# Latent attention on one core: copies of sums, transposes of maxima and place counts moved by one slot, scores 21 units ahead instead of 20

## The chip, the cores and the metric

The kernel runs on one core of a Trainium2 chip. The metric is the device time of the whole program in microseconds, the median of repeated executions. Before the change it is 3272.31 us (3 runs, 3271.25 to 3276.04).

## The reference

The program is a chain of four layers on x of shape (8, 512, 256), each followed by a residual sum and a layer norm: softmax attention with rotary positions, a quantized feed-forward, decaying linear attention, and a latent attention whose output is routed to two of eight experts. The change touches only the attention of the last layer:

```
Q = (hs @ q_w + q_b).reshape(B, S, H, HD)       # H = 16 heads, only KPH = 8 columns of each head are used
K = (hs @ k_w + k_b).reshape(B, S, H, KPH)
V = (hs @ v_w + v_b).reshape(B, S, H, KPH)
attn = softmax(Q[..., :KPH] @ K^T / sqrt(KPH))  # per head, 512 x 512
ao   = (attn @ V).reshape(B, S, H * KPH)
mla_out = concat(ao, 0) @ o_w + o_b
probs = softmax(mla_out @ router_w + router_b); top 2 of 8 experts, their weights normed
```

What follows (the experts' products, and the sum over both experts of a token) lies in the next stage, which starts when this one has ended.

## The kernel before, in words

Each layer is a block of its own, with one instruction stream for each engine and semaphores between them. `latent_attention` (from line 1418) handles one batch of 512 tokens per pass of a hardware loop.

The 16 heads are four quads (a = 0 to 3), the 512 keys four tiles (t = 0 to 3), and a quad has four heads (s). That makes 64 units (a, t, s), in this order, and for each unit TensorE does two products of 128x512. The first is the score product S (line 1660, into one of the three banks of `ps_s`), of which VectorE takes the maximum of each row, M (line 1807). When all 16 maxima of a quad are there, VectorE splits them into two parts, NH and NL (lines 1812 and 1816, into `mrow`), TensorE transposes them, TM (line 1665, four transposes), and VectorE adds them to the queries, QM (line 1822, `shifted`). The second product is then the shifted score ST (line 1672, into `ps_t`), whose exponentials X ScalarE takes (line 1918, into `pt`). When the four heads of a tile have their exponentials, TensorE forms the weighted sums A (line 1682, in two halves, into the single bank `ps_a`). After the last A of a quad ScalarE copies the sums out, OT (line 1923, `ot`), and the first A of the next quad waits for that copy, since `ps_a` is one bank.

Around these units stand the steps that occur once for a batch. For the batch to come: the transposes T of x (line 1640), the projections Y and V, and the moves of the projections into `stack` and `pad` by DMA, which SP issues (lines 1587 to 1596). For the batch that ends: the transposes BT and CT of the sums (RI and AO on VectorE between them), the output product (MT, MO), the router (RL, RT, and some 22 small VectorE operations from LG to W2), the place counts POS (lines 1713 to 1716, ten small products over the one-hot choices OH of line 1768), and with them the places PT to PI (lines 1773 to 1778), by which GpSimd scatters the rows (line 1982).

All of this is in a table of 64 slots (the code calls them gaps), filled by `put(slot, engine, step)`; each engine does the steps of slot 0, then those of slot 1, and so on, strictly in this order, and the loop goes round once for each batch. A step put with `ahead=True` belongs to the next batch; a prologue does those steps once before the loop, and an epilogue does only the others after it. In slot g TensorE does the shifted product ST of unit g + ROT (ROT = 30) and the score product S of unit g + ROT + LEAD, modulo 64. LEAD, 20 before, is how many units the scores run ahead of the shifted scores. Steps that share a slot keep the order in which they were put.

```
ROT, LEAD, ROUND = 30, 20, 16 * QUADS
m, n = (g + ROT + LEAD) % ROUND, (g + ROT) % ROUND
put(g, "tensor", ("S", *unit(m)), ...); put(g, "vector", ("M", *unit(m)), ...)
put(g, "tensor", ("ST", *unit(n)), ...); put(g, "scalar", ("X", *unit(n)), ...)
```

A score product waits for the maximum that last read its bank of `ps_s`. Unit n uses bank n % 3. Since 64 is no multiple of 3, unit 0 uses the bank of unit 63, the one directly before it; every other unit has at least two units between. The small products share two banks of `ps_m` in turn, in the order in which they stand in the table (`misc`, `bank`), and each waits until the step before it in its bank has been read (`emptied`). Before the change POS and the transposes T.0 share one bank, TM.2 and T.1 the other.

Of the kernel before, what the change touches and what calls it, by code (L numbers as in the profile page):

```python
# [1410 lines left out]
QUADS = MH // 4  # L1411
# [6 lines left out]
def latent_attention(nc, const, x_in, sorted_out, counts, pieces_in, w, name):  # L1418
# [8 lines left out]
    with ctx:  # L1427
# [59 lines left out]

        ROT, LEAD, ROUND = 30, 20, 16 * QUADS  # L1490
        ROUTE = ["LG", "LM", "LD"]
        ROUTE2 = ["ES", "ER", "PR", "V1", "EQ1", "KY1", "K1", "OH1", "P2", "V2", "EQ2", "KY2", "K2", "OH2", "OH", "TW", "TR", "W1", "W2"]
        PLACES = ["PT", "PA1", "PB1", "PA2", "PB2", "PI"]
# [3 lines left out]
        def put(gap, eng, *keys, ahead=False):  # L1497
            if gap >= ROUND:
                assert ahead
                gap, ahead = gap - ROUND, False  # L1500
            gaps.setdefault((gap, eng), []).extend(keys)
            if ahead:
                ahead_keys[eng].update(keys)

        for g in range(ROUND):
            m, n = (g + ROT + LEAD) % ROUND, (g + ROT) % ROUND
            s_ahead, x_ahead = g + ROT + LEAD >= ROUND, g + ROT >= ROUND
            put(g, "tensor", ("S", *unit(m)), ahead=s_ahead); put(g, "vector", ("M", *unit(m)), ahead=s_ahead)
            put(g, "tensor", ("ST", *unit(n)), ahead=x_ahead); put(g, "scalar", ("X", *unit(n)), ahead=x_ahead)
            if m % 16 == 15:  # L1510
                a = m // 16
                put(g, "vector", ("NH", a), ("NL", a), ahead=s_ahead); put(g + 2, "tensor", ("TM", a), ahead=s_ahead); put(g + 3, "vector", ("QM", a), ahead=s_ahead)
            if n % 4 == 3:
                a, t = n // 16, n % 16 // 4
                for half in range(2):
                    put(g + 2 + 2 * half, "tensor", ("A", a, t, half), ahead=x_ahead)
                if t == TT - 1:
                    put(g + 5, "scalar", ("OT", a), ahead=x_ahead)
        for k in range(KD):
            put(1, "tensor", ("T", k), ahead=True); put(1 + k, "scalar", ("XH", k), ahead=True); put(2, "vector", ("XL", k), ahead=True)  # L1520
        for n, g in ((1, 4), (0, 5)):
# [2 lines left out]
        end = ROUND - ROT + 2  # L1524
# [10 lines left out]
            put(end + 19 + n * 6 // 22, "vector", (k,))  # L1535
        put(end + 19, "scalar", ("EX",))
        put(end + 21, "gpsimd", ("DEST",)); put(end + 24, "gpsimd", ("MO2",)); put(end + 24, "gpsimd", *[("PF", t) for t in range(TT)])
        put(end + 26, "tensor", ("POS",))
        for k in PLACES:
            put(end + 27, "vector", (k,))  # L1540
        put(end + 27, "gpsimd", ("CNT",), ("STEP",), *[("SC", c, t) for t in range(TT) for c in range(2)])
# [2 lines left out]
        S, ahead, order = {}, {}, {}  # L1544
# [830 lines left out]
def build(nc, a, out):  # L2375
    ctx = ExitStack()
    with ctx:
        const = constants(nc, ctx)
        x1, x2, x3 = (nc.dram_tensor(n, [BATCH, SEQ, D], F32, kind="Internal").ap() for n in ("x1", "x2", "x3"))
        mla = {k[7:]: v for k, v in a.items() if k.startswith("L1_ffn_")}  # L2380
        by_expert = nc.dram_tensor("by_expert", [E_ * ROOM + E_ * P, ROW], F32, kind="Internal").ap()
        answers = nc.dram_tensor("answers", [2 * BATCH * SEQ + 2 * E_ * P, D], F32, kind="Internal").ap()
        counts = ctx.enter_context(nc.sbuf_tensor("counts", [P, E_], F32))
        inverse = nc.dram_tensor("inverse", [2, SEQ], F32, kind="Internal").ap()
        softmax_attention(nc, const, a["L0_attn_x"], x1, inverse, a["L0_attn_Wq"], a["L0_attn_Wkv"], a["L0_attn_Wo"], a["L0_attn_bo"], a["rope0"], "soft")
        quantized_ffn(nc, const, x1, x2, a["gamma_beta"], a["L0_ffn_fc1_q"], a["L0_ffn_fc1_scales"], a["L0_ffn_fc1_bias"], a["L0_ffn_fc2_q"], a["L0_ffn_fc2_scales"], a["L0_ffn_fc2_bias"], "ffn")
        decay_attention(nc, const, x2, x3, a["L1_attn_Wq"], a["L1_attn_Wkv"], a["L1_attn_Wo"], a["rope1"], a["decay_near"], a["decay_from_end"], a["decay_to_start"], "decay")
        bias_parts = nc.dram_tensor("bias_parts", [2, E_, D], F32, kind="Internal").ap()
        raw = ctx.enter_context(nc.sbuf_tensor("raw", [P, RAW, KD * 2 * D], F32))
        staged = [ctx.enter_context(nc.semaphore(f"staged{k}")) for k in range(RAW)]  # L2390
        first = [(*piece_load(mla, raw, *PIECES[c]), staged[c]) for c in range(RAW)]
        latent_attention(nc, const, x3, by_expert, counts, first, mla, "mla")
        sparse_experts(nc, const, x3, by_expert, answers, bias_parts, counts, raw, staged, mla, out, "moe")
# [67 lines left out]
```

How the kernel before makes its waits and increments, by code:

```python
    def hold(eng, semaphore, value):  # L40
        eng.wait_ge(semaphore, value)
        eng.sem_inc(nc_sem, 1)
# [292 lines left out]
                def steps(i, run):  # L335
                    in_misc = [x for x in misc if x in run or x + (0,) in run]
                    for key in run:
                        kind, j = key[0], own(i, key)
                        product = key[:2] if kind == "W" else key
                        if product in bank:
                            m = ps_m[:, bank[product], :]
                        if product in bank and (kind != "W" or key[2] == 0):
                            for seq, k in last_use(i, in_misc, product, bank, ahead["tensor"], misc):
                                who, step = emptied[k[0]](k)
                                pe.wait_ge(*who.at(seq, *step))
                        if kind == "T":
                            k = key[1]
                            if k == 0:
                                pe.wait_ge(x_loaded, 16 * j[0] + 16 * j[1] + 16)
                            for t in range(TT):
                                last = nc.tensor.transpose(m[:, P * t:P * t + P], xc[:, t, P * k:P * k + P], ident[:, :])
                        elif kind in ("Q", "KV"):
                            t = key[-1]
                            pe.wait_ge(weights_split, 2 if kind == "Q" else 1)
                            pe.wait_ge(*dve_s.at(j, "XL", KD - 1))
                            tok = slice(P * t, P * t + P)
```

## Time and profile before

| | |
|---|---|
| median of 3 runs | 3272.31 us (3271.25 to 3276.04) |
| the profiled execution, its own time | 3304.02 us |
| its span, first to last instruction | 3302.3 us |
| mean granted TensorE clock | 0.940 of full speed |
| busy over the span | PE 84%, PEld 59%, DVE 60%, ACT 39%, POOL 33% |
| scores of the latent attention, first and last start | 2204.0 and 2866.8 us |

PE is TensorE's products, PEld its weight loads, DVE VectorE, ACT ScalarE, POOL GpSimd, SP the queue of the DMA issues. The latent attention is the stretch from about 2170 to 2920 us; its loop makes seven rounds of 82 to 88 us. The end of a product is modelled (products are pipelined: the next can start while one ends), so a start is the surer number.

### The profile page before, as it was taken

The page shows a single profiled execution, that of the slowest core. Times are in us where ns is not written, and L with a number is a line of the kernel's source. Part 1 is how long each engine was busy: PE and PEld are TensorE (multiplying, and loading weights), DVE is VectorE, ACT ScalarE, POOL GpSimd, SP SyncE. Part 2 cuts the span into 40 slices and gives each one's busy share as a digit, 9 for nine tenths or more (in the row PEclk, how much of TensorE's full clock was granted, in tenths as well). Part 3 has the DMA queues.
Part 4 walks back from the last instruction along what each step waited for, and adds up shares of the span by engine and source line. Part 5 has one row for each costly group of instructions (what it writes and reads, how often), then busy time and mean ns, then how long its engine had stood idle before and what let it go on. Part 6 is the DMA issues. An engine that isn't in the chain of part 4 may idle for free. (4 is left out here: it accounts for less than half of the span.)

```text
span 3302.3 us, 62960 instructions
## 1 busy us (share of the span) xinstructions
PE 2769.0 (84%) x17098; PEld 1958.3 (59%) x17099; DVE 1988.6 (60%) x3658; ACT 1299.1 (39%) x2735; POOL 1074.4 (33%) x1447
## 2 busy tenths in 40 slices
PE   5998999999899948868888888969888888819992
PEld 4575666667566637756666666644444444408992
DVE  3666656566665647855555555556666666536664
ACT  3554554545555512212222212215454444514443
POOL 4334253433434211125555555410111111122225
PEclk8999999999999979989999999979999999959996
DMA  2101111110111120130111110032222222043225
GB/s 62 40 24 43 37 30 37 27 43 24 43 34 27 33 79 32 38 112 27 32 32 32 32 29 22 26 86 63 64 64 64 59 59 58 22 140 108 72 74 196
DMA packets 146409, 175.43 MB, mean 53 GB/s; under 512 B 21130, under 2 KB 109730, under 8 KB 145570
## 3 DMA queue, kind: packets, MB, share of 16 engines
q1 hardware_dynamic: 135076, 149.89, 15.7%
q0 software_dynamic: 6912, 18.96, 1.5%
q10 hardware_dynamic: 4224, 4.19, 0.4%
q8 instruction: 94, 1.54, 0.2%
q14 instruction: 103, 0.84, 0.1%
HBM read 90.83 MB, written 37.06 MB: 39 GB/s over the span
## 5 line engine op out<-in xcount | busy, mean ns | idle before, releaser
L560 ACT ACTIVATE soft_probs<-soft_ps_s,soft_mx 128x512 f32<-128x512 f32 x512 | 347.9, 685 | 395.4 <-DVE soft_mx L479 371.1
L479 DVE TENSOR_REDUCE soft_mx<-soft_ps_s 128x1 f32<-128x512 f32 x512 | 329.3, 685 | 236.8 <-PE soft_ps_s L389 224.2
L1807 DVE TENSOR_REDUCE mla_mx<-mla_ps_s 128x1 f32<-128x512 f32 x512 | 337.9, 686 | 188.0 <-PE mla_ps_s L1660 154.5
L1918 ACT ACTIVATE mla_pt<-mla_ps_t 128x512 f32<-128x512 f32 x512 | 292.6, 597 | 328.9 <-PE mla_ps_t L1672 302.8
L389 PE MATMUL soft_ps_s<-soft_ks,soft_qs 128*128 128x512 f32 x1024 | 309.9, 422 | 13.0 <-ACT soft_probs L560 13.0
L398 PE MATMUL soft_ps_p<-ident,soft_probs 128*128 128x128 f32 x2048 | 266.7, 273 | 12.1 <-DVE soft_mx L479 6.6
L398 PEld LDWEIGHTS soft_ps_p<-ident,soft_probs 128*128 128x128 f32 x2048 | 236.8, 141 | 47.1 <-DVE soft_mx L479 8.3
L489 DVE COPY soft_pt<-soft_ps_p 128x512 f32<-128x512 f32 x256 | 175.5, 686 | 137.7 <-PE soft_ps_p L398 130.0
L389 PEld LDWEIGHTS soft_ps_s<-soft_ks,soft_qs 128*128 128x128 f32 x1024 | 171.1, 190 | 146.9 <-issue 58.9
L1660 PE MATMUL mla_ps_s<-mla_stack,mla_pad 128*128 128x512 f32 x512 | 242.3, 480 | 12.0 <-DVE mla_mx L1807 6.4
L407 PE MATMUL soft_ps_a<-soft_pt,soft_v 128*64 128x512 f32 x1024 | 251.5, 613 | 0.0
L1672 PE MATMUL mla_ps_t<-mla_shifted,mla_pad 128*128 128x512 f32 x512 | 210.5, 413 | 3.1 <-ACT mla_pt L1918 3.0
L979 DVE TENSOR_TENSOR decay_rt<-decay_ps_m,decay_rope 128x1024 f32<-128x1024 f32 (+1 forms) x96 | 100.3, 1045 | 176.7 <-PE decay_ps_m L110 110.0
L1682 PE MATMUL mla_ps_a<-mla_pt,mla_v 128*32 128x256 f32 x2048 | 169.7, 405 | 35.1 <-ACT mla_ot L1923 18.6
L1660 PEld LDWEIGHTS mla_ps_s<-mla_stack,mla_pad 128*128 128x128 f32 x512 | 101.7, 199 | 137.9 <-DVE mla_mx L1807 72.2
L567 ACT COPY soft_pt<-soft_ps_p 128x512 f32<-128x512 f32 x256 | 149.9, 585 | 82.0 <-PE soft_ps_p L398 70.7
L1111 POOL TENSOR_TENSOR decay_rt<-decay_rt 128x256 f32<-128x256 f32 (+1 forms) x160 | 115.1, 741 | 173.4 <-DVE decay_rt L979 173.4
L588 POOL TENSOR_TENSOR soft_rt<-soft_rt 128x256 f32<-128x256 f32 (+1 forms) x192 | 120.5, 649 | 133.2 <-DVE soft_rt L466 133.2
L1067 ACT CAST decay_qs<-decay_ps_m 128x512 fp32r<-128x512 f32 x128 | 71.5, 588 | 231.1 <-PE decay_ps_m L874 230.2
L2333 POOL DMA_INDIRECT answers<-moe_blank,moe_xt x72 | 69.3, 962 | 226.8 <-DVE moe_blank L2254 226.8
L466 DVE TENSOR_TENSOR soft_rt<-soft_ps_m,soft_rope 128x1024 f32<-128x1024 f32 (+1 forms) x96 | 99.6, 1038 | 70.6 <-POOL soft_st L599 39.2
L614 POOL CAST soft_ath<-soft_ot 128x512 fp32r<-128x512 f32 x64 | 39.2, 613 | 306.4 <-DVE soft_ot L495 302.5
(359 smaller groups left out, 6678.1 us busy)
## 6 DMA issues: line engine op xcount, KB each, us to landing
soft_rrep<-inverse SPq DMA_DIRECT2D x128, 128.0 KB, 2.9
mla_pad<-mla_stack SPq DMA_DIRECT2D x256, 64.0 KB, 2.0
moe_xt<-by_expert SPq DMA_DIRECT2D x72, 129.0 KB, 2.1
soft_ks<-soft_ks SPq DMA_DIRECT2D x64, 128.0 KB, 2.3
decay_ks<-decay_ks SPq DMA_DIRECT2D x64, 128.0 KB, 2.4
raw<-in_L_ffn_w SPq DMA_DIRECT2D x16, 512.0 KB, 8.2
mla_stack<-mla_yh SPq DMA_DIRECT2D x128, 64.0 KB, 2.1
soft_xc<-in_L_attn_x SPq DMA_DIRECT2D x8, 512.0 KB, 4.3
```

The source lines that it names most:

```text
L389: last = nc.tensor.matmul(ps_s[:, s_bank(n), :], qs[:, h, P * t:P * t + P], ks[:, b, g, :], start=(b == 0), stop=(b == 1))
L398: last = nc.tensor.transpose(ps_p[:, c % 2, P * t:P * t + P], probs[:, h % 2, t, P * c:P * c + P], ident[:, :])
L407: last = nc.tensor.matmul(ps_a[HD * s:HD * s + HD, 0, :], v[:, 1, c, HD * g:HD * g + HD], weights_of(2 * p + s, c), start=(c == 0), stop=( ...
L479: op = vv.tensor_reduce(out=mx[:, h, t:t + 1], in_=ps_s[:, s_bank(4 * h + t), :], axis=AX.X, op=ALU.max, negate=True)
L489: op = vv.tensor_copy(weights_of(h, c), ps_p[:, c % 2, :])
L560: op = nc.scalar.activation(probs[:, h % 2, t, :], ps_s[:, s_bank(4 * h + t), :], ACT.Exp, bias=mx[:, h, t:t + 1], scale=1.0, accum_out=rs ...
L567: op = nc.scalar.copy(weights_of(h, c), ps_p[:, c % 2, :])
L1660: last = nc.tensor.matmul(ps_s[:, (4 * t + s + 16 * a) % S_BANKS, :], pad[:, QUADS + a, s, P * t:P * t + P], stack[:, a, :], start=True, s ...
L1672: last = nc.tensor.matmul(ps_t[:, s % 2, :], pad[:, a, s, P * t:P * t + P], shifted[:, a, :], start=True, stop=True)
L1682: last = nc.tensor.matmul(ps_a[32 * s:32 * s + 32, 0, cols], v[:, t, 4 * a + s, :], pt[:, t % 2, s, cols], start=(t == 0 and half == 0), s ...
L1807: op = vv.tensor_reduce(out=mx[:, a, t, s:s + 1], in_=ps_s[:, (16 * a + 4 * t + s) % S_BANKS, :], axis=AX.X, op=ALU.max, negate=True)
L1918: op = nc.scalar.activation(pt[:, t % 2, s, :], ps_t[:, s % 2, :], ACT.Exp, scale=KPH ** -0.5)
```

## The change

Four numbers of the table change.

```
-        ROT, LEAD, ROUND = 30, 20, 16 * QUADS
+        ROT, LEAD, ROUND = 30, 21, 16 * QUADS
...
-                put(g, "vector", ("NH", a), ("NL", a), ahead=s_ahead); put(g + 2, "tensor", ("TM", a), ahead=s_ahead); put(g + 3, "vector", ("QM", a), ahead=s_ahead)
+                put(g, "vector", ("NH", a), ("NL", a), ahead=s_ahead); put(g + 3, "tensor", ("TM", a), ahead=s_ahead); put(g + 4, "vector", ("QM", a), ahead=s_ahead)
...
                 if t == TT - 1:
-                    put(g + 5, "scalar", ("OT", a), ahead=x_ahead)
+                    put(g + 4, "scalar", ("OT", a), ahead=x_ahead)
...
-        put(end + 26, "tensor", ("POS",))
+        put(end + 27, "tensor", ("POS",))
```

S, M, NH and NL all stand one slot earlier, since LEAD is 21. TM and QM stand one slot later behind their maxima, so in the same slots as before. OT stands in the slot whose first product is the A that finishes its sums, ahead of that slot's exponential; before, it stood in the slot after, ahead of that one's exponential. On ScalarE OT thereby changes places with one exponential, X of unit (a + 1, 0, 3), four times a round. POS moves from the last slot but one to the last. The score product and maximum of one more unit now belong to the steps ahead. On GpSimd and SP the order stays the same.

First place: TensorE at the end of a round. L1713 to L1716 are POS, L1665 is TM.2, L1682 an A, L1660 a score product, L1672 a shifted one, and L1634, L1663 and L1676 set up waits. Before:

```order
L1713 MATMUL mla_ps_m<-mla_oh,mla_earlier 128x32
L1715 MATMUL mla_ps_m<-mla_oh,mla_every 128x24
L1715 MATMUL mla_ps_m<-mla_oh,mla_every 128x16
L1715 MATMUL mla_ps_m<-mla_oh,mla_every 128x8
L1716 MATMUL mla_ps_m<-mla_before,mla_every 128x32
L1634 REGISTER_ALU
L1663 REGISTER_ALU
L1665 MATMUL mla_ps_m<-ident,mla_mrow 128x128 x4
L1676 REGISTER_ALU
L1682 MATMUL mla_ps_a<-mla_pt,mla_v 32x256 x4
```

After:

```order
L1665 MATMUL mla_ps_m<-ident,mla_mrow 128x128 x4
L1676 REGISTER_ALU
L1682 MATMUL mla_ps_a<-mla_pt,mla_v 32x256 x4
L1659 REGISTER_ALU
L1660 MATMUL mla_ps_s<-mla_stack,mla_pad 128x512
L1672 MATMUL mla_ps_t<-mla_shifted,mla_pad 128x512
L1634 REGISTER_ALU
L1711 REGISTER_ALU
L1712 ISA
L1713 MATMUL mla_ps_m<-mla_oh,mla_earlier 128x32
L1715 MATMUL mla_ps_m<-mla_oh,mla_every 128x24
```

The place counts now follow TM.2, an A, a score product and a shifted one, and the loop's branch comes right behind them. The two banks of `ps_m` thereby change hands: T.0 of the next round now waits for QM.2, and T.1 for the first operation on the places, PT.

Second place: VectorE shortly before that, in slots 60 and 61. L1807 is a maximum, L1812 and L1816 are NH and NL of the third quad, L1770 to L1772 the last operations of the router. Before:

```order
L1770 RECIPROCAL mla_tr<-mla_tw 128x4
L1856 REGISTER_ALU
L1771 SCALAR_TENSOR_TENSOR mla_mo<-mla_v1,mla_tr 128x4
L1856 REGISTER_ALU
L1772 SCALAR_TENSOR_TENSOR mla_mo<-mla_v2,mla_tr 128x4
L1806 REGISTER_ALU
L1807 TENSOR_REDUCE mla_mx<-mla_ps_s 128x1
L1810 REGISTER_ALU
L1812 CAST mla_mrow<-mla_mx 128x16
L1815 REGISTER_ALU
L1816 TENSOR_TENSOR mla_mrow<-mla_mx,mla_mrow 128x16
```

After:

```order
L1807 TENSOR_REDUCE mla_mx<-mla_ps_s 128x1
L1810 REGISTER_ALU
L1812 CAST mla_mrow<-mla_mx 128x16
L1815 REGISTER_ALU
L1816 TENSOR_TENSOR mla_mrow<-mla_mx,mla_mrow 128x16
L1856 REGISTER_ALU
L1770 RECIPROCAL mla_tr<-mla_tw 128x4
L1856 REGISTER_ALU
L1771 SCALAR_TENSOR_TENSOR mla_mo<-mla_v1,mla_tr 128x4
L1856 REGISTER_ALU
L1772 SCALAR_TENSOR_TENSOR mla_mo<-mla_v2,mla_tr 128x4
```

NH and NL are now ahead of the router's last three operations and of one maximum.

Third place: VectorE in slots 12 and 13, where the last maximum of a batch, M.3.3.3, meets the copy VB of the values (L1803). Before:

```order
L1807 TENSOR_REDUCE mla_mx<-mla_ps_s 128x1
L1801 REGISTER_ALU
L1802 REGISTER_ALU
L1803 COPY mla_vn<-mla_ps_m 128x512
L1806 REGISTER_ALU
L1807 TENSOR_REDUCE mla_mx<-mla_ps_s 128x1
L1810 ISA
L1811 REGISTER_ALU
L1812 CAST mla_mrow<-mla_mx 128x16
L1815 REGISTER_ALU
L1816 TENSOR_TENSOR mla_mrow<-mla_mx,mla_mrow 128x16
```

After:

```order
L1807 TENSOR_REDUCE mla_mx<-mla_ps_s 128x1
L1810 ISA
L1811 REGISTER_ALU
L1812 CAST mla_mrow<-mla_mx 128x16
L1815 REGISTER_ALU
L1816 TENSOR_TENSOR mla_mrow<-mla_mx,mla_mrow 128x16
L1801 REGISTER_ALU
L1802 REGISTER_ALU
L1803 COPY mla_vn<-mla_ps_m 128x512
L1806 REGISTER_ALU
L1807 TENSOR_REDUCE mla_mx<-mla_ps_s 128x1
```

M.3.3.3 was behind VB and is now ahead of it, with its NH and NL.

## Rows read from the trace of the kernel before

**Rows 1.** Windows: us, then each engine's busy us, granted clock, DMA share, GB/s.

```profile
2500.50:2576.00 75.50, 66.83 (x434) 36.28 (x433) 49.34 (x95) 39.89 (x72) 8.58 (x10) 0.96 0.26 70
2576.00:2592.00 16.00, 12.72 (x79) 7.48 (x77) 12.20 (x38) 5.74 (x10) 3.38 (x9) 0.89 0.00 0
```

**Rows 2.** Waits of TensorE, 2210 to 2890 us: us in total, times, longest.

```profile
PE mla_ps_a L1682 <- ACT mla_ot L1923: 18.6, 18, 3.4
PE mla_ps_m L1665 <- DVE mla_mrow L1816: 12.3, 18, 1.0
```

**Rows 3.** Timeline (start, us, engine, instruction, idle before): copy OT.2, two A.

```profile
2534.85 0.58 ACT L1923 COPY mla_ot<-mla_ps_a 128x512 f32<-128x512 f32 x1
...
2535.48 0.42 PE L1682 MATMUL mla_ps_a<-mla_pt,mla_v 128*32 128x256 f32 x4 [0.69 <-ACT mla_ot L1923]
...
2539.17 0.42 PE L1682 MATMUL mla_ps_a<-mla_pt,mla_v 128*32 128x256 f32 x4 [0.22 <-ACT mla_pt L1918]
```

**Rows 4.** Timeline of the same round: TM.0.

```profile
2543.17 0.66 PE L1665 MATMUL mla_ps_m<-ident,mla_mrow 128*128 128x128 f32 x4 [0.53 <-DVE mla_mrow L1816]
```

**Rows 5.** Timeline of the round before, S.0.0.0; last line, pad copies at L1596.

```profile
2434.31 3.84 SPq L1596 DMA_DIRECT2D mla_pad<-mla_stack  x6
...
2436.73 1.29 DVE L1807 TENSOR_REDUCE mla_mx<-mla_ps_s 128x1 f32<-128x512 f32 x2 [1.87 <-PE mla_ps_s L1660]
...
2437.88 0.50 PE L1660 MATMUL mla_ps_s<-mla_stack,mla_pad 128*128 128x512 f32 x1
...
2439.26 0.50 PE L1660 MATMUL mla_ps_s<-mla_stack,mla_pad 128*128 128x512 f32 x1 [0.65 <-DVE mla_mx L1807]
...
DMA to landing us min/median/max: 1.9/2.0/2.0
```

**Rows 6.** Timeline at the end of the round of rows 1.

```profile
2580.84 0.40 PE L1672 MATMUL mla_ps_t<-mla_shifted,mla_pad 128*128 128x512 f32 x1
...
2582.44 0.40 PE L1713 MATMUL mla_ps_m<-mla_oh,mla_earlier 128*128 128x32 f32 x2 [1.21 <-DVE mla_oh L1768]
2582.44 0.69 DVE L1807 TENSOR_REDUCE mla_mx<-mla_ps_s 128x1 f32<-128x512 f32 x1
...
2583.56 0.69 DVE L1807 TENSOR_REDUCE mla_mx<-mla_ps_s 128x1 f32<-128x512 f32 x1
...
2584.50 0.19 DVE L1816 TENSOR_TENSOR mla_mrow<-mla_mx,mla_mrow 128x16 fp32r<-128x16 f32 x1
...
2584.74 1.11 PE L1665 MATMUL mla_ps_m<-ident,mla_mrow 128*128 128x128 f32 x4 [1.01 <-DVE mla_mrow L1816]
...
2586.80 0.80 PE L1660 MATMUL mla_ps_s<-mla_stack,mla_pad 128*128 128x512 f32 x1
...
2587.82 0.51 PE L1660 MATMUL mla_ps_s<-mla_stack,mla_pad 128*128 128x512 f32 x1
...
2588.24 0.18 DVE L1773 TENSOR_TENSOR mla_at<-mla_ps_m,mla_region 128x32 f32<-128x32 f32 x1
...
2591.17 0.66 PE L1640 MATMUL mla_ps_m<-ident,mla_xc 128*128 128x128 f32 x4 [0.80 <-DVE mla_shifted L1822]
```

**Rows 7.** Timeline at the end of another round: first and last of POS.

```profile
2410.24 0.40 PE L1713 MATMUL mla_ps_m<-mla_oh,mla_earlier 128*128 128x32 f32 x2 [1.21 <-DVE mla_oh L1768]
...
2411.68 0.61 PE L1716 MATMUL mla_ps_m<-mla_before,mla_every 128*128 128x32 f32 x2
```

**Rows 8.** Timeline some 10 us after a round's start: X, OT.1, A.2.0.0.

```profile
2513.42 0.60 ACT L1918 ACTIVATE mla_pt<-mla_ps_t 128x512 f32<-128x512 f32 x1 [5.17 <-remote]
...
2514.48 0.59 ACT L1923 COPY mla_ot<-mla_ps_a 128x512 f32<-128x512 f32 x1
...
2515.12 0.64 PE L1682 MATMUL mla_ps_a<-mla_pt,mla_v 128*32 128x256 f32 x8 [3.40 <-ACT mla_ot L1923]
```

**Rows 9.** Timeline of the epilogue: TM.3 and A.3.0.0.

```profile
2868.87 0.63 PE L1665 MATMUL mla_ps_m<-ident,mla_mrow 128*128 128x128 f32 x4 [0.61 <-DVE mla_mrow L1816]
...
2875.95 0.64 PE L1682 MATMUL mla_ps_a<-mla_pt,mla_v 128*32 128x256 f32 x8 [0.81 <-ACT mla_ot L1923]
```

## Prediction

> **What bounds the kernel now.** I read the windows first, then TensorE's waits, then the timeline at each place that the change moves. In [rows 1] one round of the latent attention (one batch, 2500.5 to some 2588 us) has TensorE busy 66.83 us of 75.50, VectorE 49.34 and ScalarE 39.89: TensorE's in-order queue sets the pace, and only its idle time can be won. At the round's end VectorE comes close to it (12.20 of 16.00 us against 12.72), so there a chain through VectorE can be the bound. [Rows 2] name the idle time that the change aims at: the weighted sums A waited 18.6 us, in 18 waits, for the copy OT of the sums before them, and the transposes TM waited 12.3 us, also in 18, for the split maxima (NH, NL). Removing a wait gives back only what lies between it and the next thing that is late, so each is replayed below with its neighbours.
>
> **The change part by part.** All differences are worked out on the profiled execution (3304.02 us, 31.7 above the median 3272.31 of the runs) and taken over to the median as they are.
>
> *Copies one slot earlier.* In [rows 3] the copy starts at 2534.85, behind an exponential, and A of the next quad, at 2535.48, has idled 0.69 us for it. An A that needs no copy still idles 0.22 us there, for its exponentials (the last of [rows 3]). With the copy queued ahead of the slot's exponential, and its sums finished by the A that opens the slot, it runs while TensorE does a score product and a shifted one. What stays is the 0.22: a gain of 0.47 us. Bounds: 0, if the exponentials move back by the copy's 0.58, and 0.69; I take 0.47, since the exponential of that slot cannot start before its own product anyway. Each round has two such copies (OT.2, OT.3; OT.0 is hidden under the router's products, OT.1 comes below): 7 x 2 x 0.47 = **6.6 us**.
>
> *Transposes TM one slot after their maxima.* TM.0 idles 0.53 us a round [rows 4]; one more slot (in this place an A, a score product and a shifted one) is over twice that, so all of it goes: 7 x 0.53 = **3.7 us** (bounds 0 and 0.53 each). TM.1 and TM.3 hardly wait now. What is new for VectorE: NH and NL of the second quad now stand ahead of the last RI and AO, whose reader CT could be up to their 0.4 us later. TensorE reaches TM.1 right behind CT and no longer waits there; I take nothing, and keep 0 to 0.4 us a round for the range.
>
> *Scores 21 ahead.* The first score product of a batch, S.0.0.0, reuses the bank of the very last one, S.3.3.3, and so waits for the maximum taken just before: 0.65 us in [rows 5], at 2439.26. It now stands where the product at 2437.88 stands and waits for the second of the two reductions that end at 2436.73 + 1.29 = 2438.02, so for 0.19 us. But it also asks for its padded rows one slot sooner: the fourth of the copies issued from 2434.31 on, each 0.64 us after the other, goes out at 2436.23 and lands 2.0 us later, at 2438.23. That is 0.35 us of waiting instead of 0.65; in other rounds the copies come sooner. I take 0.40 as the gain: 7 x 0.40 = **2.8 us** (bounds -0.3, if the copies come 0.6 later, and 0.46). The other products that move up meet rows padded long before, and the order on SP and POOL does not change.
>
> *Outside the seven rounds.* The last pass has one TM wait of 0.61 and one copy wait of 0.81 [rows 9]; the first, ahead of the loop, has of the same sizes two TM waits and one copy wait (the counts of [rows 2] contain them). It also makes one more score and maximum, at half of the 1.29 us that two take [rows 5]. 3 x 0.61 + 2 x 0.59 - 0.65 = **2.4 us** gained.
>
> *Place counts at the end of the round.* This is the term that decides, and the only one with a loss. Now TensorE is out of work at 2580.84 + 0.40 = 2581.24, idles 1.21, does the place counts POS (2582.44 to 2583.73), idles 1.01 for NL and does TM.2 at 2584.74 [rows 6]. POS fills the wait for NL. After the change NL stands right behind its maximum: it moves up by what separates that maximum from the next, 2583.56 - 2582.44 = 1.12 us, and TM.2 with it, to 2583.62. So the two idle times of 2.22 us become one of 2.38, and POS comes after it all. The pace behind: TM.2 to the score product took 2.06 us, that one to the next 1.02, and the product itself 0.80, where one in [rows 5] takes 0.50. So the clock was at the lower of its two levels (1.2 GHz) after those two idle times; the granted mean of this stretch is 0.89, of the round before it 0.96 [rows 1]. If it is again, POS starts at 2583.62 + 2.06 + 1.02 = 2586.70 and takes the 2.05 us that it took in another round (2410.24 to 2411.68 + 0.61, [rows 7]), to 2588.75. The place arithmetic on VectorE, begun at 2588.24 until now, begins at 2588.92 (0.17 for the signal, an estimate). Next comes the loop's branch, a maximum and QM.2; the x transposes wait for QM.2's bank. Until now T.1 used that bank, 2591.17 - 2588.24 = 2.93 us later; now T.0 does, at 2591.85, and T.1 half a microsecond after it, at 2592.3: **1.1 us later than now**. At the full clock (2.4 GHz) the 3.08 us shrink to some 1.54 and POS to its 1.30: T.1 at 2590.0, 1.2 us earlier. I take the lower level, since the idle time that went before it does not shrink.
>
> Shortly after, TensorE idles 3.40 us at A.2.0.0 [rows 8]: ScalarE resumes at 2513.42, does an exponential, a projection's copy and then OT.1, at 2514.48. With OT.1 first, A could start after copy and exponential, at some 2514.6 instead of 2515.12: 0.5 us back. This pause is in nearly every round. So a crossing costs 1.1 - 0.5 = 0.6 us (bounds -1.7 and 1.1), seven of them **4.2 us**.
>
> **Sum:** -6.6 - 3.7 - 2.8 - 2.4 + 4.2 = -11.3 us, 3272.3 - 11.3 = **3261.0 us**. With crossings of 0.1 to 1.1 us this case spans 3257 to 3265.
>
> **The rivals.**
> *A: the clock stays up at the crossing.* Then it gains 1.2 + 0.5 a round, and the sum is -15.5 - 11.9 = -27.4: 3245 us. For it: two waits become one, and from TM.2 on TensorE has no other pause. Against it: [rows 6], where 2.22 us of idle time were enough to bring the pace down. The Trainium skill, TensorE: Matmul & The Clock Gate, section on HAM oscillation, has it that long pauses of TensorE bring its clock down, and short ones do not. By that rule the crossing would give the 1.2 us and not cost the 1.1; the rows here speak against it. Chance 0.20.
> *B: the next thing takes over.* The crossing costs its full 1.1 without the 0.5 at OT.1 (+3.5), and the padded rows bind S.0.0.0 as long as its bank did (+2.8): -5.0 us, 3267. For it: the rows land within 0.2 us of the new need in [rows 5], and the 3.40 us pause [rows 8] is set by something other than the copy. Chance 0.20.
> *C: slower.* Ten small products at the very end of the round keep the clock low into the next round: T, the score products and the twelve of Y follow. If some 3 us of such dense work take twice as long, a crossing costs 4.1 us: -15.5 + 28.7 = +13.2, 3285 us. It decides once a crossing costs over 2.2 us, 15.5 / 7. For it: POS at the low level spans 2.05 us in [rows 7]. Against it: the product at 2587.82 already took 0.51 us [rows 6], the upper level. Chance 0.12.
>
> **How the numbers follow.** My case has 0.48. 0.2% is 6.5 us, about what a measurement tells from no change: faster is below 3265.8. That holds my case but for its edge (0.46) and A: 0.66. Slower, above 3278.9, is C: 0.12. The rest is B and that edge: 0.22. The range leaves out C and the outer ends of A and B: 3243 to 3270.
>
> **What would show it.** Right: in the profile after, the waits of A for the copy are down to the stretch near OT.1, TM.0 and S.0.0.0 idle below 0.1 and 0.4 us; ahead of TM.2 stands one idle time of about 2.4 us, and POS follows a slow score product; T.0 waits for QM.2. Wrong: POS at its fast 1.3 us in most rounds (A), S.0.0.0 released by the padded rows after 0.6 us or more (B), or score products of 0.6 us and more behind T (C). The forecast also fails if the waits for the copy only turn into waits for exponentials of the same length.

## The result and the profile after

The changed kernel takes 3261.24 us (median of 7 runs, 3259.59 to 3265.40) where the kernel before, run beside it, takes 3274.91 (7 runs): a ratio of 0.9963, 95% interval 0.9952 to 0.9975, so 8 to 16 us less. The prediction was 3261.0. The sum came close, but not by the terms that made it up: the place counts at the end of a round cost more than was forecast, the transposes and the stretches outside the rounds gave back more, and these errors largely cancel. The profiled execution after the change has an own time of 3264.03 us.

The windows of one round and of its last 16 us, in the columns of [rows 1]:

```profile
2488.40:2556.00 67.60, 64.01 (x420) 35.31 (x421) 47.61 (x89) 38.59 (x69) 8.98 (x12) 0.97 0.29 78
2556.00:2572.00 16.00, 13.34 (x75) 8.53 (x74) 11.63 (x40) 5.18 (x11) 2.29 (x7) 0.77 0.00 0
```

In the body of the round TensorE is now busy 64.01 of 67.60 us. At the end the granted clock is 0.77 where it was 0.89. The two ends are not quite the same stretch: here the window stops 1.6 us behind the next round's first score product, in [rows 1] 4.2 us behind it. TensorE's waits, 2210 to 2860 us, against [rows 2]:

```profile
PE mla_ps_m L1665 <- DVE mla_mrow L1816: 17.1, 8, 2.4
PE mla_ps_a L1682 <- ACT mla_pt L1918: 12.7, 47, 0.7
...
PE mla_ps_m L1640 <- DVE mla_shifted L1822: 2.7, 7, 1.1
...
PE mla_ps_s L1660 <- DMA mla_pad<-mla_stack: 1.9, 6, 0.4
```

The waits of A for the copy are gone; A waits for exponentials at most 0.7 us. Of the 18 waits of TM, 8 are left, and seven of them are one place, TM.2 with 2.4 us. The timeline of the same round, S.0.0.0, TM.3, OT.2 and its A, TM.0 (both TM with the product ahead of them), and the A behind OT.3:

```profile
2509.42 0.49 PE L1660 MATMUL mla_ps_s<-mla_stack,mla_pad 128*128 128x512 f32 x1 [0.30 <-DMA mla_pad<-mla_stack]
...
2510.21 0.40 PE L1672 MATMUL mla_ps_t<-mla_shifted,mla_pad 128*128 128x512 f32 x1
...
2510.45 0.60 PE L1665 MATMUL mla_ps_m<-ident,mla_mrow 128*128 128x128 f32 x4
...
2517.08 0.59 ACT L1923 COPY mla_ot<-mla_ps_a 128x512 f32<-128x512 f32 x1
...
2518.43 0.64 PE L1682 MATMUL mla_ps_a<-mla_pt,mla_v 128*32 128x256 f32 x8 [0.29 <-ACT mla_pt L1918]
...
2525.19 0.40 PE L1672 MATMUL mla_ps_t<-mla_shifted,mla_pad 128*128 128x512 f32 x1
2525.42 0.60 PE L1665 MATMUL mla_ps_m<-ident,mla_mrow 128*128 128x128 f32 x4
...
2533.50 0.64 PE L1682 MATMUL mla_ps_a<-mla_pt,mla_v 128*32 128x256 f32 x8 [0.39 <-ACT mla_pt L1918]
```

The copy now ends 0.8 us ahead of the A that needs it; what holds that A is an exponential (0.29 us, against 0.69 in [rows 3]). S.0.0.0 waits 0.30 us, for the padded rows and no longer for its bank [rows 5]. TM.0 does not wait [rows 4]. The end of the round, against [rows 6]:

```profile
2562.51 0.40 PE L1672 MATMUL mla_ps_t<-mla_shifted,mla_pad 128*128 128x512 f32 x1
...
2565.31 1.11 PE L1665 MATMUL mla_ps_m<-ident,mla_mrow 128*128 128x128 f32 x4 [2.40 <-DVE mla_mrow L1816]
...
2568.38 0.47 PE L1713 MATMUL mla_ps_m<-mla_oh,mla_earlier 128*128 128x32 f32 x2
...
2569.95 0.61 PE L1716 MATMUL mla_ps_m<-mla_before,mla_every 128*128 128x32 f32 x2
...
2570.69 0.19 DVE L1773 TENSOR_TENSOR mla_at<-mla_ps_m,mla_region 128x32 f32<-128x32 f32 x1 [1.80 <-PE mla_ps_m L1716]
...
2573.71 1.68 PE L1640 MATMUL mla_ps_m<-ident,mla_xc 128*128 128x128 f32 x8 [0.27 <-DVE mla_shifted L1822]
...
2575.15 0.48 PE L1660 MATMUL mla_ps_s<-mla_stack,mla_pad 128*128 128x512 f32 x1
```

One idle time of 2.40 us stands ahead of TM.2, POS starts 3.07 us behind TM.2, the place arithmetic at 2570.69, T.0 at 2573.71. The windows of that crossing (from the last shifted product ahead of the idle time to the score product behind T.1) show the clock in the last column but two:

```profile
2562.51:2565.31 2.80, 0.40 (x3) 0.01 (x1) 2.44 (x9) 0.64 (x2) 1.51 (x4) 0.90 0.00 0
2565.31:2573.00 7.69, 7.69 (x36) 5.08 (x36) 4.12 (x14) 1.73 (x3) 0.78 (x4) 0.50 0.00 0
2573.00:2575.15 2.15, 1.88 (x14) 1.44 (x9) 1.18 (x2) 0.28 (x2) 1.76 (x2) 0.54 0.17 61
```

From TM.2 up to T.1 the clock is at its lower level (0.50 is 1.2 GHz). The crossing takes 12.64 us.

### The profile page after: what moved, and what is told of

Same layout as the page of the kernel before. It is cut to its first block and busy times, and to the rows that moved or that the text cites. A ratio compares the mean times of both kernels' runs of the same rounds, so it can differ in the third digit from the quotient of the medians.

```text
span 3262.3 us, 62953 instructions
## 1 busy us (share of the span) xinstructions
PE 2761.6 (85%) x17098; PEld 1963.6 (60%) x17099; DVE 1987.7 (61%) x3658; ACT 1300.7 (40%) x2735; POOL 1072.1 (33%) x1447
## 3 DMA queue, kind: packets, MB, share of 16 engines
q8 instruction: 94, 1.54, 0.2%
## 5 line engine op out<-in xcount | busy, mean ns | idle before, releaser
L1807 DVE TENSOR_REDUCE mla_mx<-mla_ps_s 128x1 f32<-128x512 f32 x512 | 334.7, 685 | 135.8 <-PE mla_ps_s L1660 135.7
L1660 PE MATMUL mla_ps_s<-mla_stack,mla_pad 128*128 128x512 f32 x512 | 240.4, 477 | 9.2 <-DMA mla_pad<-mla_stack 7.2
L1672 PE MATMUL mla_ps_t<-mla_shifted,mla_pad 128*128 128x512 f32 x512 | 208.3, 409 | 0.0
L1682 PE MATMUL mla_ps_a<-mla_pt,mla_v 128*32 128x256 f32 x2048 | 169.3, 404 | 12.7 <-ACT mla_pt L1918 12.7
L1660 PEld LDWEIGHTS mla_ps_s<-mla_stack,mla_pad 128*128 128x128 f32 x512 | 100.9, 198 | 130.0 <-DVE mla_mx L1807 85.6
```

Source lines behind the costliest of these rows:

```text
L1660: last = nc.tensor.matmul(ps_s[:, (4 * t + s + 16 * a) % S_BANKS, :], pad[:, QUADS + a, s, P * t:P * t + P], stack[:, a, :], start=True, s ...
L1672: last = nc.tensor.matmul(ps_t[:, s % 2, :], pad[:, a, s, P * t:P * t + P], shifted[:, a, :], start=True, stop=True)
L1682: last = nc.tensor.matmul(ps_a[32 * s:32 * s + 32, 0, cols], v[:, t, 4 * a + s, :], pt[:, t % 2, s, cols], start=(t == 0 and half == 0), s ...
L1807: op = vv.tensor_reduce(out=mx[:, a, t, s:s + 1], in_=ps_s[:, (16 * a + 4 * t + s) % S_BANKS, :], axis=AX.X, op=ALU.max, negate=True)
```

## The experiments

Two measures are used besides the time. A **round** is the mean of six: the start of slot 0's score product in the seventh round less that in the first, by six. The **crossing** is, in a typical round, from the shifted product of slot 62 to the score product of slot 2.

| kernel | time, us | ratio to before, 95% | slot 0, rounds 1 and 7 | round | crossing |
|---|---|---|---|---|---|
| before, second profile | 3274.37 | (one run) | 2247.92, 2740.45 | 82.09 | 10.74 |
| the change | 3261.24 | 0.9963 (0.9952 to 0.9975) | 2245.62, 2734.31 | 81.45 | 12.64 |
| POS alone | 3293.41 | 1.0060 (1.0046 to 1.0073) | 2247.31, 2757.20 | 84.98 | 13.74 |
| the change, POS back | 3243.36 | 0.9908 (0.9893 to 0.9924) | 2244.67, 2715.36 | 78.45 | 8.69 |
| copies alone | 3265.94 | 0.9978 (0.9968 to 0.9987) | 2250.12, 2738.89 | 81.46 | 10.74 |
| scores, TM, QM alone | 3244.49 | 0.9911 (0.9898 to 0.9925) | 2241.70, 2715.86 | 79.03 | 8.72 |
| the change, router later | 3239.08 | 0.9897 (0.9882 to 0.9912) | 2245.50, 2711.33 | 77.64 | 8.86 |
| the same, QM.2 earlier | 3227.92 | 0.9859 (0.9844 to 0.9874) | 2244.76, 2706.20 | 76.91 | 7.23 |
| the same, MO.1 later | 3223.50 | 0.9845 (0.9831 to 0.9859) | 2249.17, 2706.24 | 76.18 | 6.23 |

### The kernel before once more

No edit.

> The kernel before once more, unchanged, for a second profile. In the first one TensorE paused for 1.9 to 3.4 us at A.2.0.0 (in one round at the shifted score after it) in six of seven rounds and again in the epilogue, and a low clock followed; all that made some 28 us in the rounds and 4 in the epilogue, about what that execution (3304.02) lay above the median (3272.31). Theory: the pauses belong to that one execution; this profile has none, rounds of 81.8 us, and an own time of 3270 to 3277. Rival: they belong to the kernel before, and the change removed them; then they are here again, rounds of 85 to 88 us in the profile, and the time is above 3295.

It took 3274.37 us, its rounds 81.5 to 82.4. The place of [rows 8] in the timeline of this second profile, A.2.0.0 without any idle time, and the window behind TM.2 of one crossing:

```profile
2505.53 0.64 PE L1682 MATMUL mla_ps_a<-mla_pt,mla_v 128*32 128x256 f32 x8
```

```profile
2573.67:2578.50 4.83, 4.83 (x18) 2.71 (x18) 2.26 (x8) 1.19 (x2) 0.32 (x2) 0.50 0.00 0
```

The theory holds: the pauses of [rows 8] were in one execution. They are in none of the nine other profiles of this study. At the pause that [rows 8] show, ScalarE had itself been idle for 5.17 us, released by nothing that the profile names (`remote`): the 3.40 us of A were a ScalarE that stood still, more than a copy that stood in the wrong place. What made the pauses was not found and not tried for, since they did not come back. So the profile after must be compared with this second one: the 40 us between the first profile and that of the change are mostly the pauses. The low clock behind TM.2 is no accident of that execution: here too it is 0.50, for 4.83 us.

### POS alone

```diff
-        put(end + 26, "tensor", ("POS",))
+        put(end + 27, "tensor", ("POS",))
```

> Of the four numbers only the place of POS changes (last slot instead of the last but one). Theory: the idle times before POS and before TM.2 become one of some 3.5 us (1.21 + 1.30 + 1.01), POS then runs at the low clock for 2.0 us, and a round gets 2 to 3 us longer: 7 x 2 to 3, so 14 to 21 us above the kernel before, 3289 to 3296. Rival (the place of POS costs nothing, since POS fills time that is waited for anyway at T.0 or T.1): within 4 us of the kernel before.

19.8 us slower, as the theory has it (the kernel before took 3273.61 beside it); a round is 2.9 us longer. In the timeline TM.2 has one idle time of 3.51 us:

```profile
2666.83 1.11 PE L1665 MATMUL mla_ps_m<-ident,mla_mrow 128*128 128x128 f32 x4 [3.51 <-DVE mla_mrow L1816]
```

### The change with POS back in its slot

```diff
-        put(end + 27, "tensor", ("POS",))
+        put(end + 26, "tensor", ("POS",))
```

> The change with POS back in the last slot but one; copies, transposes and scores as changed. Theory: TM.2 starts as long after the idle time's begin as in the changed kernel (2.4 us), but POS is done in that time, behind 1.2 us of waiting for OH, and not after it; from TM.2 to the first score product of slot 2 it takes the 6.8 us of the kernel before or less, not 9.9, so a round is 3.0 us or more shorter than with the change: 7 x 3.0 = 21, some 3240. Rival (the place of POS is neutral, the low clock and QM.2 set the crossing): within 4 us of the changed kernel, 3257 to 3265.

3243.36 us: the theory's 3240 nearly, and far from the rival's 3257. The timeline of the crossing:

```profile
2554.58 0.40 PE L1713 MATMUL mla_ps_m<-mla_oh,mla_earlier 128*128 128x32 f32 x2 [1.21 <-DVE mla_oh L1768]
...
2555.77 0.66 PE L1665 MATMUL mla_ps_m<-ident,mla_mrow 128*128 128x128 f32 x4
...
2556.93 0.75 PE L1660 MATMUL mla_ps_s<-mla_stack,mla_pad 128*128 128x512 f32 x1
...
2560.62 1.28 PE L1640 MATMUL mla_ps_m<-ident,mla_xc 128*128 128x128 f32 x8
```

TM.2 starts 2.80 us behind the start of the last shifted product (2552.97 in the same view), exactly as in the changed kernel, but POS is done by then, and T.0 stands 4.85 us behind TM.2 instead of 8.40. The clock still falls in five of the seven rounds: in three, this one among them, only at the score product (0.75 us instead of 0.50), and in two already during POS, so that those two crossings took 10.4 us and not 8.7.

### The copies alone

```diff
-                    put(g + 5, "scalar", ("OT", a), ahead=x_ahead)
+                    put(g + 4, "scalar", ("OT", a), ahead=x_ahead)
```

> Of the four numbers only OT changes (one slot earlier). Theory: the A behind OT.2 idles 0.29 us instead of 0.69 and the A behind OT.3 0.39 instead of 0.77, as in the changed kernel, 0.78 a round; with some 1 us outside the rounds 6 to 7 us below the kernel before, 3267. Rival (the exponential that now stands behind the copy comes later and takes the gain back at the next A): within 2 us of the kernel before.

7.1 us below the kernel before (3273.07 beside it). The timeline shows the A behind OT.2 and OT.3:

```profile
2523.76 0.64 PE L1682 MATMUL mla_ps_a<-mla_pt,mla_v 128*32 128x256 f32 x8 [0.29 <-ACT mla_pt L1918]
...
2539.57 0.64 PE L1682 MATMUL mla_ps_a<-mla_pt,mla_v 128*32 128x256 f32 x8 [0.39 <-ACT mla_pt L1918]
```

The rival is refuted: from slot to slot the two profiles differ by 0.40 us at the first of these A and by 0.38 us at the second, and at no other A.

### Scores 21 ahead, with TM and QM, alone

```diff
-        ROT, LEAD, ROUND = 30, 20, 16 * QUADS
+        ROT, LEAD, ROUND = 30, 21, 16 * QUADS
...
-put(g + 2, "tensor", ("TM", a), ahead=s_ahead); put(g + 3, "vector", ("QM", a), ahead=s_ahead)
+put(g + 3, "tensor", ("TM", a), ahead=s_ahead); put(g + 4, "vector", ("QM", a), ahead=s_ahead)
```

> Scores 21 ahead with TM and QM kept in their slots; OT and POS as before. Theory: TM.0 (0.53), TM.1 (0.14) and S.0.0.0 (0.35) idle less, and at the round's end POS fills the whole wait for NL, so that TM.2 no longer idles and the clock stays up in most rounds; 4.5 us a round with the copies' 0.78 were measured, so 3.7 here: about 24 us below the kernel before, 3250, and the products behind TM.2 take 0.5 us and not 0.8 in most rounds. Rival (only the idle times go and the clock falls at the crossing as before): 0.53 + 0.14 + 0.35 + 0.7 = 1.7 a round, 12 to 13 us below, 3261.

28.6 us below the kernel before, more than the theory's 24. One half of the theory fell: the products behind TM.2 are slow here too. Timeline, and windows of the crossing:

```profile
2555.36 0.66 PE L1665 MATMUL mla_ps_m<-ident,mla_mrow 128*128 128x128 f32 x4
...
2556.52 0.79 PE L1660 MATMUL mla_ps_s<-mla_stack,mla_pad 128*128 128x512 f32 x1
```

```profile
2552.57:2555.36 2.79, 1.58 (x12) 1.19 (x10) 2.43 (x9) 0.63 (x2) 1.51 (x4) 1.00 0.00 0
2555.36:2560.21 4.85, 4.85 (x28) 2.57 (x27) 3.98 (x14) 1.79 (x3) 0.78 (x4) 0.65 0.00 0
```

In this round the clock is 1.00 through POS and falls behind TM.2 and A (mean 0.65 against 0.50). The crossing gains 2.02 us (10.74 to 8.72). Of these, 1.11 lie between POS and TM.2, which starts 1.19 us behind it instead of 2.30: NL is there when POS ends, so that TM.2 does not idle. The other 0.9 lie behind TM.2, where the clock falls later.

The three parts add up: a round changes by -0.63 (copies), -3.06 (scores) and +2.89 us (POS), -0.80 in all, and the whole change measures 81.45 - 82.09 = -0.64. So copies and scores (LEAD, TM, QM and OT; with POS, the edit changes five numbers in four lines) gain some 30 us, and POS takes 18 to 20 of them back (3261.24 - 3243.36 = 17.9, and 19.8 by itself).

### The router's operations later

```diff
-            put(end + 19 + n * 6 // 22, "vector", (k,))
+            put(end + 19 + n * 8 // 22, "vector", (k,))
```

> The change, with the router's 22 small VectorE operations spread over eight slots instead of six, so that the split maxima NH and NL of the third quad stand ahead of five of them (KY2, K2, OH2, OH, TW) and no longer behind. Theory: the one idle time ahead of TM.2 shrinks from 2.4 us by the 1.65 us of those five to some 0.8, the clock stays at its upper level, POS takes 1.3 us instead of 2.0, and the crossing gets back the low clock's share too: 1.6 + 2 to 3 us a round, 25 to 32 us below the changed kernel, 3229 to 3236. Rival (VectorE is the bound at the round's end: what is moved only delays the places, so that T.0 and T.1 wait for QM.2 and PT instead): 0 to 8 us below it.

3239.08 us, 22 below the change: most of the theory's 25 to 32, and part of the rival. Timeline and windows of the crossing:

```profile
2553.27 0.66 PE L1665 MATMUL mla_ps_m<-ident,mla_mrow 128*128 128x128 f32 x4 [1.56 <-DVE mla_mrow L1816]
...
2554.99 0.30 PE L1713 MATMUL mla_ps_m<-mla_oh,mla_earlier 128*128 128x32 f32 x2
...
2559.34 1.09 PE L1640 MATMUL mla_ps_m<-ident,mla_xc 128*128 128x128 f32 x8 [1.58 <-DVE mla_shifted L1822]
```

```profile
2551.32:2553.27 1.95, 0.39 (x3) 0.01 (x1) 1.88 (x5) 1.10 (x2) 0.81 (x1) 1.00 0.00 0
2553.27:2558.00 4.73, 4.49 (x36) 2.90 (x36) 4.08 (x18) 1.68 (x3) 1.23 (x6) 1.00 0.00 0
2558.00:2560.18 2.18, 0.84 (x8) 0.85 (x9) 1.81 (x3) 0.08 (x1) 1.17 (x2) 1.00 0.00 0
```

With the idle time at 1.56 us the clock stays at its upper level in all seven rounds, with the same products in the same order on TensorE, and POS starts 1.72 us behind TM.2 where rival A had worked out 1.54. So this pair of runs prices the low clock: from TM.2 to the score product of slot 2, less the wait of T.0, it is 9.84 - 0.27 = 9.57 us after the change and 6.91 - 1.58 = 5.33 here, 4.2 us of TensorE's time a crossing. Not all of that arrives: T.0 now waits 1.58 us for QM.2, which stands on VectorE behind the place arithmetic.

### QM.2 ahead of the places, and MO.1 behind NL

The first edit, on top of the one before:

```diff
-put(g + 4, "vector", ("QM", a), ahead=s_ahead)
+put(g + (3 if a == 2 else 4), "vector", ("QM", a), ahead=s_ahead)
```

> The version with the router's operations spread over eight slots, and QM.2 in the slot of TM.2, ahead of the place arithmetic and no longer behind it. Theory: the 1.58 us that T.0 idled for QM.2 go, nothing takes their place: 7 x 1.6 = 11 us below that version, 3228. Rival (the maxima behind QM.2 and the places then come late, and the score products of the crossing wait for their banks as long): 0 to 4 us below it.

The second, on top of that:

```diff
-            put(end + g, "tensor", ("MO", h)); put(end + g + 1, "vector", ("MO", h))
+            put(end + g, "tensor", ("MO", h)); put(end + (g + 1, 25)[h], "vector", ("MO", h))
```

> As the one before, and VectorE's second output sum (MO.1, 0.68 us) in slot 61, behind NH and NL of the third quad instead of ahead of them. Theory: NL and TM.2 come 0.6 us earlier, the idle time ahead of TM.2 falls from 1.55 to 0.95: another 4 us, 3224. Rival (OH is then late, and POS waits for it by as much): no change against the one before.

3227.92 and 3223.50 us, by the medians as the theories have it, and both below the two kernels of this case. The rounds bear out only a part of that. Timeline of the first, T.0, Y.1 and S.0.0.0:

```profile
2554.01 1.09 PE L1640 MATMUL mla_ps_m<-ident,mla_xc 128*128 128x128 f32 x8
...
2558.06 0.50 PE L110 MATMUL mla_ps_m<-mla_xth,mla_wyh 128*128 128x512 f32 x1 [0.80 <-DVE mla_xtl L1789]
...
2571.98 0.50 PE L1660 MATMUL mla_ps_s<-mla_stack,mla_pad 128*128 128x512 f32 x1 [0.69 <-DVE mla_mrow L1816]
```

and of the second, TM.2 and Y.1, with the window of its whole crossing:

```profile
2550.66 0.66 PE L1665 MATMUL mla_ps_m<-ident,mla_mrow 128*128 128x128 f32 x4 [0.25 <-DVE mla_mrow L1816]
...
2559.78 0.50 PE L110 MATMUL mla_ps_m<-mla_xth,mla_wyh 128*128 128x512 f32 x1 [1.06 <-DVE mla_xtl L1789]
```

```profile
2550.01:2556.24 6.23, 5.94 (x46) 3.67 (x45) 5.73 (x22) 2.87 (x6) 2.23 (x7) 1.00 0.00 0
```

In the first, T.0 no longer waits, but "nothing takes their place" is wrong: Y.1 idles 0.80 us where it was 0.27, and S.0.0.0 idles 0.69 where it was 0.29. So a round is 0.73 us shorter and not 1.6, and the seven rounds account for 5.1 of the 11.2 us between the medians. The two profiled executions differ by 7.6 us (3236.20 and 3228.59); where the rest comes from is not shown.

In the second, a round is another 0.73 us shorter. Its runs (3218.95 to 3230.16) overlap those of the first (3225.31 to 3230.51), so the rounds show this gain and the times alone do not. NL came 1.31 us earlier (idle time 1.56 to 0.25), not 0.6. Of that, 0.2 to 0.3 us went into the rival (POS waits for OH, and starts 0.43 us behind the product ahead of it, not 0.23), and Y.1 took more, now with 1.06 us of idle time. In that crossing TensorE is busy 5.94 and VectorE 5.73 of 6.23 us, so little is left there to win.

MO.1 itself is 0.68 us. The other half of the 1.31 us is a VectorE operation of the router, EQ2 (line 1764), that ran beside GpSimd's copy of the output, MO2 (line 1965), which starts when MO.1 is done. Timelines of the first and of the second version:

```profile
2547.40 1.04 POOL L1965 COPY mla_mo<-mla_mo 128x1024 f32<-128x1024 f32 x1 [28.81 <-DVE mla_p L1762]
2547.58 0.90 DVE L1764 TENSOR_TENSOR mla_eq<-mla_p,mla_v 128x32 f32<-128x32 f32 x1
```

```profile
2549.37 0.19 DVE L1764 TENSOR_TENSOR mla_eq<-mla_p,mla_v 128x32 f32<-128x32 f32 x1
...
2552.52 1.04 POOL L1965 COPY mla_mo<-mla_mo 128x1024 f32<-128x1024 f32 x1 [31.50 <-DVE mla_oh L1768]
```

In the rounds of the nine other profiles one such operation (OH in the kernels before and after, EQ2 with the router later) takes 0.73 or 0.90 us and ends 0.04 to 0.05 us behind that copy; without the copy beside it, it takes 0.19. In the second version none is stretched. In the kernels before and after OH stands ahead of NL, so about 0.5 us of the waits for OH and NL is this; no run tried that alone.

## Why the prediction came out right, and where it was wrong

Per round, from the second profile of before to that of the change, with the predicted terms:

| term | predicted | measured |
|---|---|---|
| copies | -6.6 | 7 x (0.40 + 0.38) = -5.5 |
| transposes TM | -3.7 | 7 x (0.74 + 0.13) = -6.1 |
| S.0.0.0 | -2.8 | 7 x 0.57 = -4.0 |
| outside the seven rounds | -2.4 | -1.5 - 3.1 = -4.6 |
| crossing | +4.2 | 7 x 1.63 = +11.4 |
| sum | -11.3 | -8.8 |

Copies, TM and S.0.0.0 are each read as the change in the distance between the shifted products on either side of the place, a mean of six rounds; the crossing is the mean of six of the measure above. The own times of the two profiles differ by 10.3 us, the medians by 13.7.

- **Copies.** Right in mechanism, a little large: the wait left at A is 0.29 and 0.39 us, not 0.22.
- **TM.** The step "all of it goes" was sized by the idle time alone, and that is too small for TM.0: it gave 0.74 us and not 0.53. A product that does not wait starts ahead of the modelled end of the one before it: TM.0 at 2525.42, where the product ahead ends at 2525.19 + 0.40 = 2525.59, 0.17 us later. TM.1 lost its wait of 0.14 us in the same way, but only 0.13 us arrived: CT, the step ahead of it, now waits for the last AO, as the prediction feared (it kept 0 to 0.4 us for this in its range). CT starts 0.38 us behind the shifted product ahead of it, where the second profile of the kernel before has 0.23. The last AO and CT in the profile after:

```profile
2459.74 0.29 DVE L1832 TENSOR_TENSOR mla_ao<-mla_ps_m,mla_ri 128x128 f32<-128x128 f32 x1
...
2460.09 0.65 PE L1691 MATMUL mla_ps_m<-ident,mla_ao 128*128 128x128 f32 x4
```

- **S.0.0.0.** Right in mechanism: 0.30 us of waiting in the round shown, where 0.35 was worked out, and for the padded rows, as was said. Rival B's 0.6 us did not come. The gain is 0.57 us and not the 0.40 taken, again by more than the idle time, which falls from 0.65 us to 0.30. In the second profile of the kernel before, S.0.0.0 stood two products ahead of TM.3, which did not wait then either, so that none of this gain is TM.3's:

```profile
2515.43 0.50 PE L1660 MATMUL mla_ps_s<-mla_stack,mla_pad 128*128 128x512 f32 x1 [0.65 <-DVE mla_mx L1807]
2515.77 0.40 PE L1672 MATMUL mla_ps_t<-mla_shifted,mla_pad 128*128 128x512 f32 x1
2516.00 0.62 PE L1665 MATMUL mla_ps_m<-ident,mla_mrow 128*128 128x128 f32 x4
```

- **Outside the rounds.** Too small by half. The prologue (first T to slot 0) went from 59.79 to 58.28 us, the part behind the last round from 55.59 to 52.49. Some 1.1 us of the latter lie ahead of the A that waited for the copy: TM.3 no longer idles its 0.85 us, and that A idles 0.48 us for exponentials instead of 0.81 for the copy. The other 2.0 us are a higher clock at the last output and router products, which differs from profile to profile and is no merit shown for the change.
- **Crossing.** Step by step the replay was close: one idle time of 2.40 us (predicted 2.38), POS 3.07 us behind TM.2 (3.08), the place arithmetic 5.38 (5.30), T.0 8.40 (8.23). The signal to VectorE, put at 0.17 us without a row, took 0.13. Two sizes failed. "T.1 half a microsecond after it" took the full clock; it was still at the lower level (0.54), and T.1 came 0.9 us behind T.0. So a typical crossing is 12.64 - 10.74 = 1.9 us longer, not 1.1; with the first two rounds, where the clock fell later (0.75 and 0.65), the mean of six is 1.63. And "0.5 us back" at OT.1, which was to pay for half of it, rested on a pause that other executions do not have; in this point rival B had it right.
- **The basis.** "Taken over to the median as they are" hid this: the profile read was 32 us above its median, and the text took that for an offset without asking where it lay. It lay in the pauses, one of which then entered a term.

The total came out by luck in part: what the crossing cost beyond its term (7.2 us) and what the copies missed of theirs (1.1 us) largely cancel against what TM, S.0.0.0 and the outside gained beyond theirs (2.4, 1.2 and 2.2 us). The median beside it was 3274.91 and not 3272.31, so the change itself gave 13.7 us where 11.3 was forecast; 4.9 us of the 13.7 stand in no term of the table.

Rival A (the clock stays up at the crossing) did not happen. Rival C did not decide: 1.63 us a crossing is below its 2.2, though a part of its mechanism came, as the clock stayed low up to and through T (0.54). The Trainium skill, TensorE: Matmul & The Clock Gate, section on HAM oscillation, has it that short pauses do not bring the clock down. The trace differs: behind 2.40 us of idle time the clock fell in all seven rounds, in five of them at once. The measurement decides, as it was taken in the prediction.

## What to carry to other kernels

Filler work that covers one wait should not be moved behind the operation that waits without asking what covers that wait afterwards: here ten small products moved by one slot cost 20 us, because two short idle times became one, and the work was then done on top, at half the clock. A gain is tried part by part: two of its three parts together were worth over twice the whole. When a profiled execution lies a per cent above its median, find where that per cent is before any term is read from it.

## What the runs showed of the hardware

The lower clock is not a matter of idle time alone. In the version with the router later TensorE idled 1.56 us ahead of TM.2 and another 1.58 at T.0, and the clock stayed at 1.00 through the whole crossing, in all seven rounds. With POS back it idled less, 0.27 us at the last score product and 1.21 ahead of POS, then did the ten small products, and the clock fell during or behind them in five of seven rounds; with scores alone, POS in the same place, in all seven. Behind 2.40 and 3.51 us of idle time it fell in every round, and after the change it was granted 0.50 for 7.69 us.

A wait that goes can give back more than its idle time: TM.0 idled 0.53 us and gave 0.74, since a product that does not wait starts ahead of the modelled end of the one before. And small VectorE operations can be held up beside a GpSimd copy: 0.73 to 0.90 us instead of 0.19, in nine of ten profiles, and not in the one whose copy ran beside others.
